# VectorE's order in slot 0 and around the block norm: feed-forward chunks ahead of the rotary products, the norm's steps apart

## The chip, the core and the metric

One core of one Trainium2 chip. The metric is the device time of one execution in microseconds. Five engines run their own instruction streams and meet at semaphores: PE (TensorE), DVE (VectorE), ACT (ScalarE), POOL (GpSimd) and SP (SyncE, which here only issues DMAs).

## The reference

The input x is [4, 1024, 128]. It is layer-normalised to xn, and the result is x + A(xn) + F(xn).

A is a block of retention: a group norm over 16 groups of 8 channels (mean and variance over channels and time), queries and keys normalised to length one, a causal score with a decay per head, an output matrix, a residual; then a second group norm ("block norm" below), two matrices of width 256 with SiLU between them, and a residual.

F is two layers of local attention (8 heads of 64, windows of 64 tokens, each with the window before it):

```python
q = l2norm(q) * qs;  k = l2norm(k) * ksc
q, k = rotary_xpos(q, k)          # q * cos * scale + rotate_half(q) * sin * scale
o = local_attention(q, k, v)
x = x + o @ wo
h = layernorm(shift_token(x)) * lg + lb
a, g = split(h @ w1 + b1)         # 341 each
x = x + (a * gelu(g)) @ w2 + b2
```

## The kernel before, in words

The work is cut into steps of 128 tokens. A step (l, t) is layer l (0 or 1) and token tile t (0 to 7), for all four batches. Within a step there is a slot k for each batch (0 to 3). `run_bodies` (L304) writes the sequence of bodies out by hand: a body has a step `new` whose projections run now, the step before it, `old`, whose attention ends now, and the one before that, `ff`, whose feed-forward runs now. So `ff` is there from new = (0,2) on, and the feed-forward of layer 0 runs under new = (0,2) to (0,7), (1,0) and (1,1), that of layer 1 under (1,2) to (1,7) and in a last body without `new`. Steps of layer 0 end with the retention of all four batches; the block A's own feed-forward runs in slots 0 and 1 of the later steps (`block_tile`).

Each engine runs its own list of such bodies and waits only at semaphores, so the order within an engine's list is fixed by the code. For slot 0 with a feed-forward the lists are:

- **TensorE** (`pe_slot` L1354): transposes of the batch that is two slots back, value matmul into pV, scores, transposes of softmax weights, then the query and key matmul into pQK (L1405), feed-forward chunks 0 and 1 (`pe_hidden` L1454, L1467), transposes of the attention output, in layer 1 the block's output matmuls (L1475), feed-forward chunk 2, and the output projection of the three chunks (`pe_ffn_chunk` L1485, matmuls at L1489) with the weighted values (L1333) between chunks 1 and 2 of it. Each projection chunk waits for `hf_done`, which VectorE gives.
- **ScalarE** (`act_slot` L608): exponential, a table load, Gelu of chunk 0 (L736), the square of pQK (L650), Gelu of chunk 1, an eviction of the attention output (L729), Gelu of chunk 2.
- **VectorE** (`dve_slot` L943, `dve_rotate` L858): row maximum and subtraction for the softmax (L918, L920), chunk 0 of the feed-forward (`dve_hidden` L996, an operation at L1000), the sum of squares (L910), the product with the cosines (`turn_cos`, L867), chunk 1, the product with the sines (`turn_sin`, L867), chunk 2, division of the attention output (`dve_output`, L928 and L930), the feed-forward's end (L1010), the residual of batch 0 (L940).
- **GpSimd** (`pool_slot` L421): from the sum of squares a clamp (L461) and a power (L463), the addition of the two products (L476) and the scaling (L483).

The chunks are counted from 0 in the code and from 1 in the texts: "chunk 2" is `dve_hidden(eng, ff, 1)`, "chunk 3" is `dve_hidden(eng, ff, 2)`. The two "turning products" are `turn_cos` and `turn_sin`, of 128 x 1024 each.

The block norm's statistics are gathered once, at (1,0). VectorE aggregates them ahead of slot 1 (`dve_group_stats(eng, 1)`), TensorE averages them over the groups with a small matmul into pV in slot 2 (`pe_group_norm` L1730), and TensorE's value matmul of slot 3, which writes pV again, waits until VectorE has read the average:

```python
if new == (1, 0) and k == NB - 1:
    eng.wait_ge(gn[1]["dve"], 4)
eng.matmul(pV[:, :], hT[:, k, :], wqkv[:, l, 1024:1536], start=True, stop=True).then_inc(S["v_mm"], 1)
```

VectorE reads it in `dve_group_spread` (L1165), ahead of everything else of slot 3: a copy out of pV (L1169) and three operations of 128 x 4 (L1170 to L1172); GpSimd takes a power of the result (`pool_group_norm` L541) ahead of its own slot 3; and VectorE makes scale and shift from it in `dve_group_scale` (L1174, operations at L1178 to L1180), ahead of everything else of slot 0 of (1,1). ScalarE uses them in `act_block_in` (L791), behind the Gelus of that slot. Each of these small operations is followed by a wait of VectorE for its own semaphore (`group_step`). The first group norm, number 0, uses the same functions at the kernel's start.

Of the kernel before, what the change touches and what calls it, by code (L numbers as in the profile page):

```python
# [13 lines left out]
NB = 4  # L14
# [79 lines left out]
def program(nc, a, out):  # L94
    with ExitStack() as ctx:
# [36 lines left out]
        def c(name, k=0):  # L132
            return col[:, COLS[name] + k:COLS[name] + k + 1]
# [158 lines left out]
        def is_start(step):  # L292
            return step[0] == 0 and is_first(step)
# [564 lines left out]
        def dve_rotate(eng, step, k, weighted, ff=None, normed=None):  # L858


            S, (l, t), n = LS, step, count(step, k)
            qk = pQK[:, :].rearrange("p (g h d) -> p g h d", g=2, h=H)
            rot = pQK[:, :].rearrange("p (g h s d) -> p g h s d", g=2, h=H, s=2)[:, :, :, ::-1, :]
            cos = rope[l][:, t, 0:2, :].unsqueeze(2).broadcast_to([P, 2, H, DH])
            sin = rope[l][:, t, 2:4, :].rearrange("p g (s d) -> p g s d", s=2).unsqueeze(2).broadcast_to([P, 2, H, 2, 32])
            def turn(m, src, by, shape, **sizes):
                eng.tensor_tensor(m.rearrange(shape, g=2, h=H, **sizes), src, by, ALU.mult).then_inc(S["mul_done"], 1)  # L867

            def turn_cos():
                need(eng, S["add_done"], n - 1)  # L870
                need(eng, S["qkn_done"], n - 1)
                turn(m1[:, k % 2, :], qk, cos, "p (g h d) -> p g h d", d=DH)

            def turn_sin():
                need(eng, S["add_done"], n)
                turn(m2[:, :], rot, sin, "p (g h s d) -> p g h s d", s=2, d=32)

            if k == NB - 1 and l == 0:
                dve_retention_qk(eng, t, 0)
                eng.wait_ge(S["sq_done"], n + 1)  # L880
                turn_cos()
                if normed:
                    dve_residual(eng, normed, k)
                dve_place_keys(eng, t, 0)
                turn_sin()
                if weighted:
                    dve_output(eng, weighted[2])
                dve_retention_qk(eng, t, 1)
                return
            if ff:  # L890
                dve_hidden(eng, ff, 0)
            eng.wait_ge(S["sq_done"], n + 1)
            dve_sum_squares(eng, n, k)
            if weighted:
                dve_output(eng, weighted[2])
            if k == NB - 1 and l == 1 and normed:
                dve_ln(eng, normed)
            if k == 0 and is_start(step):
                dve_group_stats(eng, 0)
            turn_cos()  # L900
            if k == NB - 1 and l == 1 and normed:
                dve_ln_apply(eng, normed)
            if ff:
                dve_hidden(eng, ff, 1)
            turn_sin()

        def dve_sum_squares(eng, n, k):
# [5 lines left out]
        def dve_scores(eng, b, n):  # L913

            S = LS
            eng.wait_ge(S["s_mm"], n + 1)
            sc = pS[:, :].rearrange("p (h n) -> p h n", h=H)
            eng.tensor_reduce(mx[:, :], sc, AX.X, ALU.max).then_inc(S["mx_done"], 1)  # L918
            eng.wait_ge(S["mx_done"], n + 1)
            eng.tensor_tensor(pr[:, b % 2, :, :], sc, mx[:, :].unsqueeze(2).broadcast_to([P, H, P]),  # L920
                              ALU.subtract).then_inc(S["sub_done"], 1)
# [21 lines left out]
        def dve_slot(eng, new, old, ff, k):  # L943
            retain = k == NB - 1 and new and new[0] == 0
            retained = old and k == 0 and old[0] == 0
            if retained:
                dve_retention_out(eng, old[1])
            if ff and k == 0 and not is_scaled_early(ff):
                dve_ln_apply(eng, ff)
            if retained:  # L950
                dve_retention_stats(eng, old[1])
            turned = at(new, old, k - 2)
            if turned:
                dve_scores(eng, turned[1], turned[2])
            if k > 0 and old and not retain:
                dve_residual(eng, old, k)
            weighted = at(new, old, k - 3)
            if k == 0 and ff:
                if new:
                    dve_rotate(eng, new, 0, None, ff)  # L960
                else:
                    dve_hidden(eng, ff, 0)
                    dve_hidden(eng, ff, 1)
                dve_hidden(eng, ff, 2)
                if weighted:
                    dve_output(eng, weighted[2])
                dve_ffn_out(eng, ff)
            elif new:
                dve_rotate(eng, new, k, weighted, normed=old)
            elif weighted:  # L970
                dve_output(eng, weighted[2])
            if k == 0 and old and new:
                if ff:
                    eng.wait_ge(LS["x2_done"], step_count(ff) + 1)
                dve_residual(eng, old, 0)
            if ff and ff[0] == 1 and k == 1:
                dve_final(eng, ff[1])
# [18 lines left out]
        def dve_hidden(eng, step, k):  # L996
            S, l, ct = LS, step[0], step_count(step)
            m, pag = CHUNKS[k][1], ffn_banks[k]
            eng.wait_ge(S["gelu_done"], NC * ct + k + 1)
            eng.scalar_tensor_tensor(out=hf[0:m, k, :], in0=pag[0:m, 0:512], scalar=b1e[0:m, l, 0, k:k + 1],  # L1000
                                     in1=gg[0:m, k % 2, :], op0=ALU.add, op1=ALU.mult).then_inc(S["hf_done"], 1)
# [149 lines left out]
        def group_step(eng, k, value, ins):  # L1151

            ins.then_inc(gn[k]["dve"], 1)
            eng.wait_ge(gn[k]["dve"], value)

        def dve_group_stats(eng, k):

            for b in range(NB):
                eng.bn_aggr(cmv[:, b, :], cbst[k][:, b, :, :]).then_inc(gn[k]["agg"], 1)
            eng.wait_ge(gn[k]["agg"], NB)  # L1160
            group_step(eng, k, 1, eng.tensor_copy(cst2[:, 0, :], cmv[:, :, 0]))
            group_step(eng, k, 2, eng.tensor_tensor(cst2[:, 1, :], cmv[:, :, 0], cmv[:, :, 0], ALU.mult))
            group_step(eng, k, 3, eng.tensor_tensor(cst2[:, 1, :], cst2[:, 1, :], cmv[:, :, 1], ALU.add))

        def dve_group_spread(eng, k):  # L1165

            g = gn[k]
            eng.wait_ge(g["mm"], 1)
            group_step(eng, k, 4, eng.tensor_copy(gst[:, :, :], (pS, pV)[k][:, 0:2 * NB].rearrange("p (s b) -> p s b", s=2)))  # L1169
            group_step(eng, k, 5, eng.tensor_tensor(gtmp[:, 1, :], gst[:, 0, :], gst[:, 0, :], ALU.mult))  # L1170
            group_step(eng, k, 6, eng.tensor_tensor(gtmp[:, 0, :], gst[:, 1, :], gtmp[:, 1, :], ALU.subtract))
            eng.tensor_scalar(gtmp[:, 0, :], gtmp[:, 0, :], EPS, None, ALU.add).then_inc(g["var"], 1)  # L1172
# [11 lines left out]
        def _(eng):  # L1184
# [50 lines left out]
            def body(new, old, ff):  # L1235
                for k in slots(new):
                    if new and is_start(new):
                        if k == 0:
                            input_stats()
                            eng.wait_ge(rope_done, 6)  # L1240
                        if k == 2:
                            dve_group_scale(eng, 0, c("ng"), c("nb"))
                    if k == 0 and new == (1, 0):
                        eng.wait_ge(rope_done, 6 * DEPTH)
                    if new == (1, 0) and k == 1:
                        eng.wait_ge(A["cs"], NB * NT)
                        dve_group_stats(eng, 1)
                    if new == (1, 0) and k == NB - 1:
                        dve_group_spread(eng, 1)
                    if new == (1, 1) and k == 0:  # L1250
                        dve_group_scale(eng, 1, c("fg"), c("fb"))
                    dve_slot(eng, new, old, ff, k)
                    if k == 0 and new and is_start(new):
                        dve_group_spread(eng, 0)
                    if k == 1 and new and is_start(new):
                        bias_into_ffn()
                    if k == 2 and new and is_start(new):
                        gain_into_ffn()
                if new and new[0] == 0:
                    dve_retention(eng, new[1], old)  # L1260
# [551 lines left out]
```

## Time and profile before

| what | us |
|---|---|
| median of 3 runs | 919.24 |
| lowest and highest run | 918.93, 920.19 |
| the profiled execution, its own time | 919.0 |
| its span in the trace | 917.2 |
| busy: TensorE, VectorE, GpSimd, ScalarE | 859.2, 647.3, 599.6, 556.1 |

All times of the trace are counted from the start of the span. A chain row is start, duration, engine, tile, line; a timeline row is start, duration, engine, line, operation, output and inputs, count, and in brackets the idle time before it and what ended it. Matmul rows overlap, as matmuls are pipelined.

### The profile page before, as it was taken

What the parts mean: (1) busy time and instruction counts of PE and PEld (TensorE: products, weight loads), DVE (VectorE), ACT (ScalarE), POOL (GpSimd) and SP (SyncE); (2) the same over time, 40 slices, a digit from 0 to 9 for tenths busy, and PEclk for the clock granted to TensorE, in tenths of its full rate; (3) what the DMA queues carried; (4) which work ended last, traced back from release to release, by engine and by line L of the source; (5) the groups of instructions that cost most, each with busy time, mean ns of one, the idle gap of its engine ahead of it and who ended that gap; (6) DMA issues with size and microseconds to landing.
All of it is one profiled execution on the core that took longest, in us unless ns stands there. A gap on an engine that the chain in (4) does not pass through costs nothing.

```text
span 917.2 us, 26458 instructions
## 1 busy us (share of the span) xinstructions
PE 859.2 (94%) x10918; PEld 585.2 (64%) x10918; DVE 647.3 (71%) x1119; ACT 556.1 (61%) x1109; POOL 599.6 (65%) x471
## 2 busy tenths in 40 slices
PE   1778999999999999999999989999999999999998
PEld 0446675776757767577676656666665757575756
DVE  4886766867767767677686776768585858685854
ACT  0365565766657567566676547575757575766663
POOL 4585758866676667666585664858585767667641
PEclk9899999999999999999999999999999999999999
DMA  9310211202112111020120211213131312131201
GB/s 297 72 39 19 46 23 33 51 18 41 30 21 56 21 30 42 17 53 17 36 48 16 44 40 27 55 27 76 27 80 24 79 25 73 32 73 25 53 1 36
DMA packets 127811, 41.82 MB, mean 46 GB/s; under 512 B 103715, under 2 KB 126925, under 8 KB 127565
## 3 DMA queue, kind: packets, MB, share of 16 engines
q1 hardware_dynamic: 122516, 38.82, 18.8%
q10 hardware_dynamic: 5177, 1.31, 0.7%
q8 instruction: 88, 1.44, 0.7%
q14 instruction: 30, 0.25, 0.1%
HBM read 9.70 MB, written 2.10 MB: 13 GB/s over the span
## 4 chain that ended last, share of the span: by engine, by line
PE 70%; DVE 16%; issue 6%; ACT 5%; POOL 2%; DMA 1%; SPq 0%; POOLq 0%; DVEq 0%; ACTq 0%
PE pQK L1405 9%; PE pT L1274 6%; PE pS L1333 6%; PE pT L1317 5%; PE pS L1306 5%; PE pV L1372 5%; DVE m L867 4%; PE pM L1489 4%; PE pM L1351 4%; PE pQK L1722 4%; PE pT L1467 3%; DVE hn L993 2%; PE pS L1293 2%; PE pM L1345 2%; PE pV L1351 2%
## 5 line engine op out<-in xcount | busy, mean ns | idle before, releaser
L463 POOL TENSOR_TENSOR rn<-rn,half_neg 128x16 f32<-128x16 f32 x64 | 187.4, 2929 | 5.3
L476 POOL TENSOR_TENSOR m<-m 128x1024 f32<-128x1024 f32 x64 | 150.8, 2356 | 0.1
L1405 PE MATMUL pQK<-wqkv,hT 128*128 128x512 f32 x256 | 123.0, 603 | 5.7 <-DVE m L867 5.7
L483 POOL TENSOR_TENSOR qkn<-m,rn 128x1024 f32<-128x1024 f32 x64 | 121.7, 1902 | 4.4
L461 POOL TENSOR_SCALAR rn<-ss 128x16 f32<-128x16 f32 x64 | 16.3, 254 | 158.4 <-DVE ss L910 157.1
L918 DVE TENSOR_REDUCE mx<-pS 128x8 f32<-128x1024 f32 x64 | 77.9, 1217 | 55.1 <-PE pS L1306 55.0
L687 ACT ACTIVATE prT<-pT 128x1024 f32<-128x1024 f32 x64 | 65.5, 1024 | 67.9 <-PE pT L1317 67.7
L650 ACT ACTIVATE sq<-pQK 128x1024 f32<-128x1024 f32 x64 | 65.4, 1022 | 35.2 <-PE pQK L1405 35.0
L681 ACT ACTIVATE kT<-pT 128x512 f32<-128x512 f32 x64 | 38.2, 597 | 72.2 <-PE pT L1274 72.2
L910 DVE TENSOR_REDUCE ss<-sq 128x16 f32<-128x1024 f32 x64 | 77.5, 1212 | 4.7 <-ACT sq L650 4.6
L722 ACT ACTIVATE pr<-pr 128x1024 f32<-128x1024 f32 x64 | 67.3, 1052 | 22.2 <-DVE pr L920 22.2
L920 DVE TENSOR_TENSOR pr<-pS,mx 128x1024 f32<-128x1024 f32 x64 | 78.4, 1225 | 2.2
L867 DVE TENSOR_TENSOR m<-pQK,rope 128x1024 f32<-128x1024 f32 x64 | 76.3, 1216 | 0.0
L867 DVE TENSOR_TENSOR m<-pQK,tab 128x1024 f32<-128x1024 f32 x64 | 76.2, 1212 | 0.0
L1333 PEld LDWEIGHTS pS<-vmix,prT 128*64 128x64 f32 x1024 | 64.5, 137 | 18.4 <-issue 13.8
L1274 PE MATMUL pT<-cst,qkn 128*128 128x128 f32 x512 | 69.5, 279 | 4.3 <-issue 3.4
L1333 PE MATMUL pS<-vmix,prT 128*64 128x65 f32 x1024 | 73.3, 225 | 0.0
L1333 PE MATMUL pS<-vown,prT 128*64 128x65 f32 x1024 | 73.3, 225 | 0.0
L1372 PE MATMUL pV<-wqkv,hT 128*128 128x512 f32 x128 | 67.3, 608 | 5.7 <-DVE gst L1169 2.7
L1405 PEld LDWEIGHTS pQK<-wqkv,hT 128*128 128x128 f32 x256 | 44.8, 192 | 41.4 <-issue 31.6
L1317 PE MATMUL pT<-cst,pr 128*128 128x128 f32 x512 | 70.0, 280 | 0.0
L1306 PE MATMUL pS<-kT,qT 64*64 64x128 f32 x2048 | 67.9, 271 | 0.0
(228 smaller groups left out, 1855.1 us busy)
## 6 DMA issues: line engine op xcount, KB each, us to landing
vmix<-vown SPq DMA_DIRECT2D x124, 128.0 KB, 2.8
kT<-kT SPq DMA_DIRECT2D x60, 128.0 KB, 2.7
x<-in_L_attn_x SPq DMA_DIRECT2D x4, 512.0 KB, 9.6
hT<-xnT SPq DMA_DIRECT2D x64, 32.0 KB, 1.9
xs<-in_L_attn_x SPq DMA_DIRECT2D x8, 256.0 KB, 3.1
hT<-x2T SPq DMA_DIRECT2D x64, 32.0 KB, 1.9
out<-aqkT SPq DMA_DIRECT2D x7, 256.0 KB, 2.2
wqkv<-in_L_ffn_wqkv SPq DMA_DIRECT2D x2, 768.0 KB, 10.0
```

The source lines that it names most:

```text
L463: eng.tensor_tensor(rn[:, k % 2, :], rn[:, k % 2, :], half_neg[:, 0:2 * H], ALU.pow).then_inc(S["rn_done"], 1)
L476: eng.tensor_tensor(m1[:, k % 2, :], m1[:, k % 2, :], m2[:, :], ALU.add).then_inc(S["add_done"], 1)
L483: eng.tensor_tensor(qkn[:, k % 2, :].rearrange("p (h d) -> p h d", d=DH), m1[:, k % 2, :].rearrange("p (h d) -> p h d", d=DH), rn[:, k % 2 ...
L867: eng.tensor_tensor(m.rearrange(shape, g=2, h=H, **sizes), src, by, ALU.mult).then_inc(S["mul_done"], 1)
L918: eng.tensor_reduce(mx[:, :], sc, AX.X, ALU.max).then_inc(S["mx_done"], 1)
L920: eng.tensor_tensor(pr[:, b % 2, :, :], sc, mx[:, :].unsqueeze(2).broadcast_to([P, H, P]), ALU.subtract).then_inc(S["sub_done"], 1)
L1274: mm = eng.transpose(pT[:, j * P:(j + 1) * P], qkn[:, b % 2, j * P:(j + 1) * P], ident)
L1306: mm = eng.matmul(pS[64 * w:64 * w + 64, col0:col0 + P], qT[r, j, 64 * w:64 * w + 64], keys, start=False, stop=True, skip_group_check=True)
L1317: mm = eng.transpose(pT[:, j * P:(j + 1) * P], pr[:, b % 2, j, :], ident)
L1333: mm = eng.matmul(pS[64 * w:64 * w + 64, col0:col0 + DH + 1], prT[:, i, 64 * w:64 * w + 64], (vown if w else vmix)[b][:, 2 * j + g, :], st ...
L1372: eng.matmul(pV[:, :], hT[:, k, :], wqkv[:, l, 1024:1536], start=True, stop=True).then_inc(S["v_mm"], 1)
L1405: mm = eng.matmul(pQK[:, g * 512:(g + 1) * 512], hT[:, k, :], wqkv[:, l, g * 512:(g + 1) * 512], start=True, stop=True)
```

## The change

Three edits, all in VectorE's list:

- In slot 0 with a feed-forward, chunk 2 goes ahead of the product with the cosines, and chunk 3 goes between the two products (it was behind both). In the last body, which has no `new`, the order stays.
- The copy of the block norm's average is taken out of `dve_group_spread` into `dve_group_fetch`; for the block norm it is made in slot 2 of (1,0), ahead of the products, and no longer at the start of slot 3. For the first group norm it stays right ahead of the spread.
- For the block norm, the rest of the spread goes from ahead of slot 3 of (1,0) to behind that slot's row maximum and subtraction, and the scale goes from ahead of slot 0 of (1,1) to behind that slot's row maximum and subtraction.

```diff
@@ -897,11 +897,15 @@
                 dve_ln(eng, normed)
             if k == 0 and is_start(step):
                 dve_group_stats(eng, 0)
+            if ff:
+                dve_hidden(eng, ff, 1)
+            if step == (1, 0) and k == 2:
+                dve_group_fetch(eng, 1)
             turn_cos()
             if k == NB - 1 and l == 1 and normed:
                 dve_ln_apply(eng, normed)
             if ff:
-                dve_hidden(eng, ff, 1)
+                dve_hidden(eng, ff, 2)
             turn_sin()
 
         def dve_sum_squares(eng, n, k):
@@ -952,6 +956,10 @@
             turned = at(new, old, k - 2)
             if turned:
                 dve_scores(eng, turned[1], turned[2])
+            if new == (1, 0) and k == NB - 1:
+                dve_group_spread(eng, 1)
+            if new == (1, 1) and k == 0:
+                dve_group_scale(eng, 1, c("fg"), c("fb"))
             if k > 0 and old and not retain:
                 dve_residual(eng, old, k)
             weighted = at(new, old, k - 3)
@@ -961,7 +969,7 @@
                 else:
                     dve_hidden(eng, ff, 0)
                     dve_hidden(eng, ff, 1)
-                dve_hidden(eng, ff, 2)
+                    dve_hidden(eng, ff, 2)
                 if weighted:
                     dve_output(eng, weighted[2])
                 dve_ffn_out(eng, ff)
@@ -1162,11 +1170,14 @@
+        def dve_group_fetch(eng, k):
+
+            eng.wait_ge(gn[k]["mm"], 1)
+            group_step(eng, k, 4, eng.tensor_copy(gst[:, :, :], (pS, pV)[k][:, 0:2 * NB].rearrange("p (s b) -> p s b", s=2)))
+
         def dve_group_spread(eng, k):
 
             g = gn[k]
-            eng.wait_ge(g["mm"], 1)
-            group_step(eng, k, 4, eng.tensor_copy(gst[:, :, :], (pS, pV)[k][:, 0:2 * NB].rearrange("p (s b) -> p s b", s=2)))
...
@@ -1245,12 +1256,9 @@
                     if new == (1, 0) and k == 1:
                         eng.wait_ge(A["cs"], NB * NT)
                         dve_group_stats(eng, 1)
-                    if new == (1, 0) and k == NB - 1:
-                        dve_group_spread(eng, 1)
-                    if new == (1, 1) and k == 0:
-                        dve_group_scale(eng, 1, c("fg"), c("fb"))
                     dve_slot(eng, new, old, ff, k)
                     if k == 0 and new and is_start(new):
+                        dve_group_fetch(eng, 0)
                         dve_group_spread(eng, 0)
```

## Rows read from the trace of the kernel before

**Rows 1.** The page's chain that ended last: shares of the span by engine.
```profile
PE 70%; DVE 16%; issue 6%; ACT 5%; POOL 2%; DMA 1%; SPq 0%; POOLq 0%; DVEq 0%; ACTq 0%
```

**Rows 2.** The chain in order of time, step (0,3), slot 0: start, us, what.
```profile
206.61 1.22 DVE m L867
207.82 0.67 DVE hidden L1000
208.54 1.13 PE pM L1489 x2
```

**Rows 3.** The timeline of the same slot.
```profile
205.33 0.69 ACT L736 ACTIVATE gg<-pS,b1e 128x512 f32<-128x512 f32 x1
...
207.15 1.02 PE L1489 MATMUL pM<-hidden,w 128*128 128x512 f32 x2
207.35 0.68 ACT L736 ACTIVATE gg<-pT,b1e 85x512 f32<-85x512 f32 x1 [0.85 <-PE pT L1467]
...
210.66 2.36 POOL L476 TENSOR_TENSOR m<-m 128x1024 f32<-128x1024 f32 x1
```

**Rows 4.** Who waited for VectorE's chunks (L1000): us, times, whole span.
```profile
  PE pM L1489: 2.9, 8
```

**Rows 5.** The timeline of slot 0 of a step of layer 1.
```profile
648.56 1.88 PE L1489 MATMUL pM<-hidden,w 128*128 128x512 f32 x4
...
648.76 0.68 ACT L736 ACTIVATE gg<-pT,b1e 85x512 f32<-85x512 f32 x1 [1.83 <-PE pT L1467]
...
650.44 2.36 POOL L476 TENSOR_TENSOR m<-m 128x1024 f32<-128x1024 f32 x1
```

**Rows 6.** GpSimd's timeline: the clamp of slot 1, layer 0, then layer 1.
```profile
221.26 0.25 POOL L461 TENSOR_SCALAR rn<-ss 128x16 f32<-128x16 f32 x1 [6.26 <-DVE ss L910]
...
616.50 0.25 POOL L461 TENSOR_SCALAR rn<-ss 128x16 f32<-128x16 f32 x1 [8.97 <-DVE ss L910]
```

**Rows 7.** The timelines of VectorE, GpSimd and TensorE at (1,0), slots 2 to 3.
```profile
526.29 0.69 DVE L930 TENSOR_TENSOR o<-pS,rec 128x512 f32<-128x512 f32 x1
...
529.16 0.15 DVE L1169 COPY gst<-pV 128x8 f32<-128x8 f32 x1
...
529.55 2.28 DVE L1171 TENSOR_TENSOR gtmp<-gst,gtmp 128x4 f32<-128x4 f32 x1
...
529.46 2.35 POOL L476 TENSOR_TENSOR m<-m 128x1024 f32<-128x1024 f32 x1
531.88 1.90 POOL L483 TENSOR_TENSOR qkn<-m,rn 128x1024 f32<-128x1024 f32 x1
...
529.47 1.66 PE L1372 MATMUL pV<-wqkv,hT 128*128 128x512 f32 x2 [2.67 <-DVE gst L1169]
```

**Rows 8.** The chain at (1,0), slot 3, and in an undisturbed slot of layer 1.
```profile
534.86 1.72 PE pQK L1405 x4
...
537.51 0.04 DVE xr L940
...
625.75 0.86 PE pV L1372 x2
...
629.29 1.72 PE pQK L1405 x4
```

**Rows 9.** Windows: busy PE, PEld, DVE, ACT, POOL, granted clock, DMA share, GB/s.
```profile
529.40:533.50 4.10, 4.04 (x40) 2.22 (x41) 2.58 (x4) 0.60 (x1) 4.02 (x3) 0.58 0.08 20
...
207.00:210.00 3.00, 2.64 (x18) 0.89 (x18) 3.00 (x4) 2.17 (x3) 2.92 (x3) 1.00 0.00 0
```

**Rows 10.** VectorE's timeline at the kernel's start: the first group norm's last spread step.
```profile
44.50 1.76 DVE L1172 TENSOR_SCALAR gtmp<-gtmp 128x4 f32<-128x4 f32 x1
```

**Rows 11.** VectorE's timeline at (1,1), slot 0.
```profile
544.87 0.22 DVE L1178 TENSOR_SCALAR gsc<-grs,col 128x4 f32<-128x4 f32 x1
...
545.59 1.23 DVE L918 TENSOR_REDUCE mx<-pS 128x8 f32<-128x1024 f32 x1
...
551.28 0.75 DVE L1000 SCALAR_TENSOR_TENSOR hidden<-pT,b1e,gg 128x512 f32<-128x512 f32 x1 [3.21 <-ACT gg L736]
```

## Prediction

> **What bounds the kernel now.** I read the page's chain of waits first, to see whose time the span is: TensorE holds 70% of it and VectorE 16% [rows 1]. So a VectorE order can gain only where TensorE stands still for it. Then I looked in the chain, in order of time, for VectorE pieces between TensorE pieces, and in the timeline for what each engine did there.
>
> Three places show. The first is slot 0 of every step in which the feed-forward of layer 0 runs. The chain there goes from the first turning product straight into feed-forward chunk 2 on VectorE and from that into TensorE's second half of the output projection [rows 2]. Chunk 2 had its Gelu at 205.33+0.69 = 206.02, before the first turning product began [rows 2, 3]: it only stands in line behind it. TensorE's wait for it comes in 8 steps, 2.9 us in all [rows 4]: the steps (0,2) to (0,7), (1,0) and (1,1). In slot 0 of (1,2) to (1,7) it is not there: four matmuls of the projection run in one piece [rows 5], since TensorE has the block's own output matmuls to do before.
>
> The second is one stall at (1,0), slots 2 to 3: TensorE waits 2.67 us for the copy of block norm's average out of pV, which VectorE makes behind both turning products [rows 7], and then runs at a granted clock of 0.58, so partly at 1.2 GHz, for some microseconds [rows 9]. The third is the start of (1,1), where the three small steps of the scale stand on the path ahead of the row maximum [rows 11].
>
> **Chunk 2 ahead of the first product.** Chunk 2 starts where the first product started, at 206.61, and ends at about 207.35 (0.74 as now). TensorE starts the first chunk's projection at 207.15 and two such matmuls take 0.86 of its time (four take 1.88, two 1.02) [rows 3, 5]. So the second could start at 208.01 with its input 0.6 us ready, instead of 208.54 [rows 2]: 0.53 us saved per step, 8 times, **4.24 us**. The 0.36 a step that the wait list shows is the same gap without the pipelined end.
>
> Does it last? From 208.54 the chain is TensorE alone to slot 3, where ScalarE and GpSimd carry it through the retention. Everything that these wait for follows from TensorE's matmuls in the same slots, so it moves with them. I cost the downstream at nothing for that reason; the rival below prices its failure.
>
> **Chunk 3 ahead of the second product.** In those 8 steps its Gelu ends at 207.35+0.68 = 208.03 [rows 3]; VectorE reaches it at about 208.45, without a wait. The second product then starts 0.66 later than now, ends at about 210.3, and GpSimd, which adds the two products, starts at 210.66 anyway, behind its power [rows 3]. From (1,2) on, 6 steps, the Gelu ends at 648.76+0.68 = 649.44 [rows 5], half a microsecond after VectorE gets there; the second product ends at about 651.35, 1.3 us later, and GpSimd's add starts at 651.4 instead of 650.44 [rows 5]. GpSimd then has 6.26 us (a step of layer 0) or 8.97 us (one of layer 1) of idle before the next sum of squares reaches it [rows 6], so its results are still early for TensorE, and the next slot's query and key matmuls come later still. Cost: nothing; the cover is that idle time, and without it the cost would be the delay itself. TensorE gains nothing from chunk 3, for it does the weighted values first. Behind the second product VectorE divides the output, whose matmuls end at about the same time.
>
> **The average read at slot 2.** The copy moves from 529.16 to the end of the output division, where the products began: 526.29+0.69, less the usual overlap, 526.90. TensorE's value matmul started 0.31 after the copy, so it comes at 527.21 instead of 529.47 [rows 7]: 2.26 saved, with 0.4 of idle left, as TensorE was done at 526.80. From the value matmul to the query and key matmul it took 534.86−529.47 = 5.39; in an undisturbed slot 629.29−625.75 = 3.54 [rows 7, 8]. That is another 1.85 if the clock stays up: 4.11 together. The copy and its own wait put the products back by 0.2, which GpSimd's power covers.
>
> **The spread behind the row maximum.** What is left of it, three small operations, now meets GpSimd. GpSimd's add of 529.46 keeps its time; VectorE is through the row maximum and its subtraction at about 531.8. The rows show VectorE's little SBUF operations held by that add and by the scale behind it: 2.28 us until the add's end [rows 7], 1.76 at the start of the kernel until the scale's [rows 10]. I take the second pattern: two of the three get through around 531.9, the third at the scale's end, 531.88+1.90 = 533.8 [rows 7]. The residual of batch 3, which is on the path, would be wanted at 537.51−4.11 = 533.40 [rows 8], so it is late by 0.45. Bounds: nothing, if all slip through, and 0.85, if all come behind the scale. GpSimd's power for block norm starts behind the spread, at about 533.9; what GpSimd does next, the layer norm of that step, hangs on the same residual by way of TensorE's transposes and VectorE's statistics, so it isn't kept waiting: free.
>
> **The scale behind the row maximum.** The row maximum of (1,1) starts 545.59−544.87 = 0.72 earlier [rows 11], and with it exponential and Gelu. The three steps fall into the 3.2 us in which VectorE waits for that Gelu [rows 11]; behind GpSimd's add and scale again they might end up to 0.3 late. I take 0.72, bounds 0.4 and 0.72. ScalarE needs the scale only behind the last Gelu.
>
> **Sum.** 4.24 + 4.11 − 0.45 + 0.72 = 8.6 us. The profiled execution took 919.0 (span 917.2), so 910.4; the median is 0.24 above it: **910.6**. A difference of 0.2%, 1.8 us, is about what a measurement of this kernel can tell from none.
>
> **Weighed against a page.** The rows have the small operations pass beside GpSimd's long power (the scale's at 544.87 took 0.22) and held only by its wide add and scale [rows 10, 11]. The Trainium skill, page "SBUF — State Buffer", section "Who interferes with whom", says that whichever of the two engines starts first has the shared pair of ports for the whole instruction and that the other is fully blocked, and names VectorE operations with two SBUF inputs and tensor_scalar. By that rule, each of the spread's steps can meet a whole instruction: the third rival.
>
> **Rivals.**
> 1. *The gap moves on* (0.07): TensorE starts chunk 2 sooner and waits as long at the end of each layer 0 step, on ScalarE or GpSimd. Against it: the chain is solid TensorE behind the gap. Only the last two places gain, 4.38: 914.9.
> 2. *The clock falls all the same* (0.07): 0.4 us of idle stay at (1,0). The 1.85 is not won: 912.5. Against it: over 207 to 210, gap included, the granted clock is 1.00 [rows 9].
> 3. *GpSimd blocks every step* (0.05): 0.85 for 0.45 at the spread and 0.3 at the scale: 911.3.
> 4. *Slower* (0.03): the second turning product becomes the bound. It is late by 0.66 in 8 steps and 1.3 in 6, 13 us; if GpSimd's add and scale were already the last thing that TensorE waits for, this would be paid and the 4.24 not won: 919.2+13.1−4.4 = 928. It decides once GpSimd's idle of 6.26 and 8.97 is gone, which the rows don't show.
> 5. *Nothing* (0.03): the same TensorE places are held by another wait, so that less than 1.8 us is left.
>
> **How the numbers follow.** The forecast has the remaining 0.75; alone it reaches from 909.5 (no wait at the spread, and the runs' own scatter) to 911.5. The range takes in rivals 2 and 3 and half of the 4.24 lost: 909.2 to 913.5, which leaves out rivals 1, 4 and 5, about 0.13. Faster 0.94, same 0.03, slower 0.03.
>
> **What would show it.** Right: TensorE's wait for chunk 2 gone from the wait list, the projection's four matmuls in one piece at each of the 8 steps; the wait for the copy down from 2.7 to 0.4 and the granted clock at 1.00 behind it; the spread's last step lengthened to some 1.8 us and batch 3's residual right behind it; the row maximum of (1,1) right behind the turning product; GpSimd's add in layer 1 waiting about 1 us for VectorE. Wrong: a new TensorE idle named after VectorE's products or GpSimd's scale, or slot 0 of layer 0 shortened by less than 0.5 us from its first Gelu to the residual behind it.

## The result, and the profile after

The changed kernel took 911.0 us (median of 4 runs, 907.27 to 911.71) against 919.72 for the kernel before (4 runs, 918.93 to 920.66): a ratio of 0.9896, 95% interval 0.9875 to 0.9917. The forecast was 910.6 us. The profiled execution took 911.7 with a span of 909.9, 7.3 shorter than before.

The page's chain has moved from VectorE to TensorE, as [rows 1] compared with this:

```profile
PE 80%; DVE 10%; issue 4%; POOL 2%; ACT 2%; DMA 1%; SPq 0%; POOLq 0%; DVEq 0%; ACTq 0%
```

Slot 0 of (0,3) in the timeline, the same slot as [rows 2, 3]:

```profile
208.86 0.74 DVE L1008 SCALAR_TENSOR_TENSOR hidden<-pS,b1e,gg 128x512 f32<-128x512 f32 x1
209.40 1.88 PE L1497 MATMUL pM<-hidden,w 128*128 128x512 f32 x4
...
210.65 0.74 DVE L1008 SCALAR_TENSOR_TENSOR hidden<-pT,b1e,gg 85x512 f32<-85x512 f32 x1
...
212.29 1.13 PE L1497 MATMUL pM<-hidden,w 85*128 85x512 f32 x2
```

Four matmuls of the projection now stand in one row, where before the second pair stood apart. The last pair of the kernel before:

```profile
210.68 1.12 PE L1489 MATMUL pM<-hidden,w 85*128 85x512 f32 x2
```

From the first pair to the last it takes 212.29−209.40 = 2.89; before it took 210.68−207.15 = 3.53. So the slot is 0.64 shorter. The list of who waited for the chunks (us, times; L1497 is the projection) has TensorE's own row of 2.9 us in 8 waits [rows 4] gone; what is left at L1497 are weight loads, which run beside matmuls:

```profile
  PEld pT L1475: 2.6, 9
  PEld pM L1497: 1.9, 8
  PE pT L1475: 0.6, 1
```

At (1,0), slots 2 to 3, the timelines of VectorE, TensorE and GpSimd, to be held against [rows 7]:

```profile
519.11 1.96 PE L1413 MATMUL pQK<-wqkv,hT 128*128 128x512 f32 x4
...
524.17 0.15 DVE L1176 COPY gst<-pV 128x8 f32<-128x8 f32 x1
...
529.27 1.89 DVE L1181 TENSOR_TENSOR gtmp<-gst 128x4 f32<-128x4 f32 x1
531.19 0.16 DVE L1182 TENSOR_TENSOR gtmp<-gst,gtmp 128x4 f32<-128x4 f32 x1
531.39 0.17 DVE L1183 TENSOR_SCALAR gtmp<-gtmp 128x4 f32<-128x4 f32 x1
531.47 0.29 DVE L944 TENSOR_TENSOR xr<-pM,xnT 128x128 f32<-128x128 f32 x1
...
524.48 1.10 PE L1380 MATMUL pV<-wqkv,hT 128*128 128x512 f32 x2 [0.41 <-DVE gst L1176]
...
528.09 1.88 PE L1413 MATMUL pQK<-wqkv,hT 128*128 128x512 f32 x4
...
529.24 1.90 POOL L483 TENSOR_TENSOR qkn<-m,rn 128x1024 f32<-128x1024 f32 x1
```

TensorE's wait for the copy is 0.41 instead of 2.67, and the windows (columns as in [rows 9]) show the clock at its full 2.4 GHz behind it, where it was 0.58:

```profile
524.00:528.00 4.00, 3.59 (x51) 2.55 (x51) 3.82 (x5) 1.51 (x4) 3.97 (x2) 1.00 0.20 50
```

At (1,1) the row maximum follows the turning product, and the scale falls into the wait for the Gelu [rows 11]:

```profile
537.70 1.22 DVE L867 TENSOR_TENSOR m<-pQK,tab 128x1024 f32<-128x1024 f32 x1
538.83 1.22 DVE L922 TENSOR_REDUCE mx<-pS 128x8 f32<-128x1024 f32 x1
...
541.22 0.86 DVE L1189 TENSOR_SCALAR gsc<-grs,col 128x4 f32<-128x4 f32 x1
542.11 0.17 DVE L1190 TENSOR_TENSOR gtmp<-gst,gsc 128x4 f32<-128x4 f32 x1
542.31 1.80 DVE L1191 TENSOR_SCALAR gsh<-gtmp,col 128x4 f32<-128x4 f32 x1
544.59 0.75 DVE L1008 SCALAR_TENSOR_TENSOR hidden<-pT,b1e,gg 128x512 f32<-128x512 f32 x1 [0.48 <-ACT gg L736]
```

**Where the time went.** The table gives, for every kernel of this text, the start of the first Gelu of (0,2), the time from there to that of (1,2), and the two steps between that have little noise: from the Gelu of (1,0) to that of (1,1), and from (1,1) to (1,2). All are read from ScalarE's timeline (L736).

```
kernel                first   (0,2) to (1,2)   (1,0)   (1,1)
before                145.33      451.70       50.22   46.45
changed               147.67      442.05       45.56   45.90
e1 changed again      145.04      441.90       45.40   45.89
e2 chunks only        148.49      445.75       49.53   45.83
e3 norm only          145.77      447.07       46.17   46.46
e4 spread with copy   146.89      441.99       44.97   45.89
e5 chunk 2 only       145.45      444.47       45.83   46.11
e6 chunk 3 only       144.12      447.89       46.18   46.45
e7 chunks late        145.96      455.92       47.32   47.59
e8 copy moved only    146.60      442.90       46.82   45.83
```

Between these Gelus the changed kernel is 9.65 faster. Its profiled execution lost 2.34 ahead of them, in two steps that the change doesn't touch: together −7.3, the difference of the spans. Of the 2.34, 1.62 come from a fall of TensorE's clock in step (0,1), told in the last section. Every later step of layer 1 takes 47.25 in both kernels. Of the 9.65, slot 0 gives 8 times 0.64, that is 5.1. Step (1,0) gives another 4.0: the wait for the copy, from the query and key matmul of slot 2 (pQK in the rows) to the value matmul of slot 3 (pV), 529.47−521.83 = 7.64 before and 524.48−519.11 = 5.37 now (2.27); from there to the next query and key matmul, 5.23 and 3.61 (1.62, the clock); from that to the residual, 2.81 and 3.38 (a loss of 0.57, the spread); and from the turning product to the row maximum, 1.85 and 1.13 (0.72). The rows of the kernel before that these rest on, beside [rows 7, 8, 11]:

```profile
521.83 1.96 PE L1405 MATMUL pQK<-wqkv,hT 128*128 128x512 f32 x4
...
534.70 1.88 PE L1405 MATMUL pQK<-wqkv,hT 128*128 128x512 f32 x4
...
537.51 0.29 DVE L940 TENSOR_TENSOR xr<-pM,xnT 128x128 f32<-128x128 f32 x1 [1.54 <-PE pM L1351]
...
543.74 1.22 DVE L867 TENSOR_TENSOR m<-pQK,tab 128x1024 f32<-128x1024 f32 x1
```

The remaining half microsecond is the sum of differences of both signs between layer 0's steps. In (0,3), which is 1.26 shorter instead of 0.64, the rest arises in the retention part, where TensorE's stops differ from profile to profile.

### The profile page after: what moved, and what is told of

Read it like the earlier page. It is cut to its first block, busy times and chain, and to the rows that moved or that the text cites. A ratio compares the mean times of both kernels' runs of the same rounds, so it can differ in the third digit from the quotient of the medians.

```text
span 909.9 us, 26458 instructions
## 1 busy us (share of the span) xinstructions
PE 858.7 (94%) x10918; PEld 587.4 (65%) x10918; DVE 649.7 (71%) x1119; ACT 556.2 (61%) x1109; POOL 600.1 (66%) x471
## 4 chain that ended last, share of the span: by engine, by line
PE 80%; DVE 10%; issue 4%; POOL 2%; ACT 2%; DMA 1%; SPq 0%; POOLq 0%; DVEq 0%
PE pQK L1413 11%; PE pT L1325 6%; PE pT L1282 6%; PE pT L1475 6%; PE pS L1341 6%; PE pS L1314 5%; PE pV L1380 5%; PE pM L1497 5%; PE pM L1359 4%; PE pQK L1730 4%; DVE m L867 3%; PE pS L1475 3%; PE pS L1301 2%; PE pM L1353 2%; PE pV L1359 2%
## 5 line engine op out<-in xcount | busy, mean ns | idle before, releaser
L1341 PEld LDWEIGHTS pS<-vmix,prT 128*64 128x64 f32 x1024 | 64.5, 137 | 18.4 <-issue 13.8
```

The costliest lines, as they stand in the source:

```text
L1341: mm = eng.matmul(pS[64 * w:64 * w + 64, col0:col0 + DH + 1], prT[:, i, 64 * w:64 * w + 64], (vown if w else vmix)[b][:, 2 * j + g, :], st ...
```

## The experiments

**e1: the changed kernel again**, on one chip with e2 to e4. No edit.

> The changed kernel once more, to share a chip with the parts. Theory (each place pays for itself): slot 0 shorter by 0.63 us in 8 steps (5.0) and 4.0 at the block norm, 9.0 in all, so a ratio of about 0.990; the profile from the first Gelu of (0,2) to that of (1,2) shorter by 9 to 10 us, and the first two steps, which the change leaves alone, anywhere within 2.5 us of those of before. Rival (the start belongs to the change): the first two steps are again 2.3 us longer than before.

Measured: 910.59 us against 919.16, ratio 0.9900 (0.9885 to 0.9915). From Gelu to Gelu 9.8 shorter than before, and the first steps 0.3 shorter: the 2.3 that the first profile lost there are not the change's. Over the ten profiles the first Gelu of (0,2) stands anywhere between 144.12 and 148.49.

**e2: the chunks alone.**

```diff
-            if step == (1, 0) and k == 2:
-                dve_group_fetch(eng, 1)
             turn_cos()
...
-            if new == (1, 0) and k == NB - 1:
-                dve_group_spread(eng, 1)
-            if new == (1, 1) and k == 0:
-                dve_group_scale(eng, 1, c("fg"), c("fb"))
...
+                    if new == (1, 0) and k == NB - 1:
+                        dve_group_fetch(eng, 1)
+                    if new == (1, 0) and k == NB - 1:
+                        dve_group_spread(eng, 1)
+                    if new == (1, 1) and k == 0:
+                        dve_group_scale(eng, 1, c("fg"), c("fb"))
                     dve_slot(eng, new, old, ff, k)
```

> Chunks 2 and 3 ahead of the products; block norm as before. Theory: 8 times 0.63 us = 5.0 us faster (about 914.5), TensorE's four projection matmuls in one piece, and the stall at (1,0), 2.7 us, there again with its low clock. Rival (the gap moves on to the end of the step): under 2 us faster.

Measured: 914.32 us, ratio 0.9941 (0.9928 to 0.9953), 4.8 faster than before. The stall and the low clock are there again, in TensorE's timeline:

```profile
527.35 2.05 PE L1380 MATMUL pV<-wqkv,hT 128*128 128x512 f32 x2 [2.67 <-DVE gst L1170]
```

and in the window behind it:

```profile
527.30:531.40 4.10, 4.05 (x40) 2.21 (x41) 2.64 (x4) 0.60 (x1) 4.02 (x3) 0.59 0.02 5
```

The slot's gain stays to the end of the steps ((1,1) takes 45.83 instead of 46.45); the rival that the gap moves on falls.

**e3: the block norm alone.** The chunks go back to their old places.

```diff
-            if ff:
-                dve_hidden(eng, ff, 1)
...
             turn_cos()
...
             if ff:
-                dve_hidden(eng, ff, 2)
+                dve_hidden(eng, ff, 1)
             turn_sin()
...
-                    dve_hidden(eng, ff, 2)
+                dve_hidden(eng, ff, 2)
```

> Block norm's copy, spread and scale at their new places; chunks as before. Theory: 4.0 us faster (about 915.5): 2.26 of the wait, 1.65 of the clock, 0.72 of the scale, less 0.57 at the residual behind the spread. Rival (the clock falls all the same): 2.4 us faster and a granted clock below 1 behind the copy.

Measured: 915.28 us, ratio 0.9957 (0.9943 to 0.9972), 3.9 faster than before, with a granted clock of 1.00 behind the copy. The rival that the clock falls all the same falls here: the stretch from the value matmul to the next query and key matmul takes 3.60 to 3.61 in all eight profiles in which TensorE waits 0.41. 4.8 and 3.9 add to 8.7; both together gave 8.6 on this chip: the parts add.

**e4: the spread right behind the copy**, in slot 2.

```diff
             if step == (1, 0) and k == 2:
                 dve_group_fetch(eng, 1)
+                dve_group_spread(eng, 1)
             turn_cos()
...
-            if new == (1, 0) and k == NB - 1:
-                dve_group_spread(eng, 1)
```

> The changed kernel, but with the three spread steps right behind the copy, in slot 2 of (1,0), while GpSimd is in its power of 128x16. Theory (GpSimd's long power doesn't hold VectorE, only its wide add and scale do): the three steps take 0.16 to 0.2 each, the residual of batch 3 comes 2.8 us behind the query and key matmul instead of 3.4, and the whole is 0.5 to 0.6 us faster than the changed kernel. Rival (any GpSimd instruction holds the ports to its end): the first step lasts some 2 us, to the end of the power, the products and the row maximum come that much later, and the residual comes later than in the changed kernel: 1 to 2 us slower than it.

Measured: 909.88 us, ratio to before 0.9894 (0.9877 to 0.9911). Against the changed kernel's 910.59 that is too little to tell by the times; the trace tells what happens at this place. The timelines of VectorE and GpSimd at (1,0):

```profile
524.12 0.16 DVE L1180 TENSOR_TENSOR gtmp<-gst 128x4 f32<-128x4 f32 x1
524.32 0.16 DVE L1181 TENSOR_TENSOR gtmp<-gst,gtmp 128x4 f32<-128x4 f32 x1
524.51 0.17 DVE L1182 TENSOR_SCALAR gtmp<-gtmp 128x4 f32<-128x4 f32 x1
...
530.65 0.29 DVE L945 TENSOR_TENSOR xr<-pM,xnT 128x128 f32<-128x128 f32 x1 [1.31 <-PE pM L1358]
...
523.60 2.93 POOL L463 TENSOR_TENSOR rn<-rn,half_neg 128x16 f32<-128x16 f32 x1
```

All three steps pass in 0.16 to 0.17 in the middle of GpSimd's power of 2.93, and VectorE is idle ahead of the residual again, which comes 530.65−527.84 = 2.81 behind the query and key matmul, as before the change. Step (1,0) takes 44.97 instead of the 45.40 of e1. From Gelu to Gelu it takes 441.99, e1 441.90: over the whole kernel a gain of this size is not shown.

**e5: chunk 2 alone.** Chunk 3 goes back behind both products; this run and the next three had another chip, on which the kernel before took 917.88.

```diff
-            if ff:
-                dve_hidden(eng, ff, 2)
             turn_sin()
...
-                    dve_hidden(eng, ff, 2)
+                dve_hidden(eng, ff, 2)
```

> The changed kernel, but chunk 3 behind both products as before; chunk 2 stays ahead of the first. Theory (all of the slot's gain is chunk 2's): the same time as the changed kernel within 0.2%, slot 0 shorter by 0.63 us as there, and GpSimd's add in layer 1 no longer waits for the second product. Rival (chunk 3 has a share): slower than the changed kernel by a few tenths of a us in each of 8 steps, 2 to 4 us, with TensorE waiting for chunk 3 at the projection's last pair.

Measured: 911.68 us, ratio 0.9929 (0.9907 to 0.9950). The times leave both open, as the interval overlaps the changed kernel's; the trace decides for a share. Step (1,1) takes 46.11, between 45.90 and 46.45, and the timeline of slot 0 of (0,4) shows a wait that is in neither kernel:

```profile
265.65 1.88 PE L1495 MATMUL pM<-hidden,w 128*128 128x512 f32 x4
...
268.03 0.74 DVE L1006 SCALAR_TENSOR_TENSOR hidden<-pT,b1e,gg 85x512 f32<-85x512 f32 x1
...
268.82 1.12 PE L1495 MATMUL pM<-hidden,w 85*128 85x512 f32 x2 [0.21 <-DVE hidden L1006]
```

The list of who waited has it 7 times, 1.5 us in all. Once chunk 2 is early, TensorE is done with the weighted values before a chunk 3 that stands behind both products. So of the 0.55 that the change takes off step (1,1), chunk 2 gives 0.34 and chunk 3 the other 0.21. My theory, that chunk 3 gives none, failed, and the rival's mechanism is what the trace shows. Its size was 2 to 4 us: 8 times 0.21 are 1.7, and from Gelu to Gelu e5 takes 444.47, 2.4 to 2.6 more than the changed kernel in its two profiles.

**e6: chunk 3 alone.** Chunk 2 goes back behind the first product, chunk 3 stays ahead of the second.

```diff
-            if ff:
-                dve_hidden(eng, ff, 1)
...
             turn_cos()
...
             if ff:
+                dve_hidden(eng, ff, 1)
                 dve_hidden(eng, ff, 2)
             turn_sin()
```

> The changed kernel, but chunk 2 behind the first product as before, and chunk 3 right behind it ahead of the second product. Theory: the gap in the projection is back (0.36 us of wait in 8 steps), so 5.0 us slower than the changed kernel: about 915.5. Rival (chunk 3 carries the gain): within 2 us of the changed kernel.

Measured: 914.05 us, ratio 0.9957 (0.9939 to 0.9975), the same ratio as the block norm alone. TensorE's wait for chunk 2 is back, 2.8 us in 8 waits, and (1,1) takes 46.45 as before. The interval lies clear of the changed kernel's in e1 (0.9885 to 0.9915), so the rival falls: chunk 3 gives nothing while chunk 2 is late.

**e7: both chunks late**, behind both products.

```diff
-            if ff:
-                dve_hidden(eng, ff, 1)
...
             turn_cos()
...
+            turn_sin()
             if ff:
-                dve_hidden(eng, ff, 2)
-            turn_sin()
+                dve_hidden(eng, ff, 1)
...
-                    dve_hidden(eng, ff, 2)
+                dve_hidden(eng, ff, 2)
```

> The changed kernel, but both chunks behind both products. Theory (TensorE follows chunk 2 one for one once it is late): chunk 2 comes 1.14 us later than before, so in 8 steps slot 0 is 1.14 us longer than before (9.1 us), and in the 6 steps of layer 1, where chunk 2 had some 0.5 us to spare, 0.6 us longer (3.6): about 12.7 us slower than before, less the 4.0 of the block norm: 928. Rival (other waits hide behind it): less than 5 us slower than before.

Measured: 927.75 us, ratio 1.0106 (1.0076 to 1.0137), 9.9 slower than before. Step (1,1) takes 1.14 more than before. From its first pair to its second the projection takes 212.62−210.10 = 2.52 in slot 0 of (0,3), 1.13 more than before [rows 2, 3]: TensorE follows chunk 2 one for one. Each step of layer 1 takes 48.03 instead of 47.25, 0.78 more, as against the 0.6 expected. TensorE's rows, slot 0 of (0,3) and of a step of layer 1:

```profile
210.10 1.02 PE L1495 MATMUL pM<-hidden,w 128*128 128x512 f32 x2
212.62 1.12 PE L1495 MATMUL pM<-hidden,w 128*128 128x512 f32 x2 [1.50 <-DVE hidden L1006]
...
655.73 1.12 PE L1495 MATMUL pM<-hidden,w 128*128 128x512 f32 x2 [0.51 <-DVE hidden L1006]
```

8 times 1.14 and 6 times 0.78 are 13.8; less the 4.0 of the block norm that leaves 9.8, where 9.9 were measured. The rival, that other waits hide behind it, falls.

**e8: of the block norm only the copy moved**; spread and scale stay ahead of the row maxima.

```diff
-            if new == (1, 0) and k == NB - 1:
-                dve_group_spread(eng, 1)
-            if new == (1, 1) and k == 0:
-                dve_group_scale(eng, 1, c("fg"), c("fb"))
...
+                    if new == (1, 0) and k == NB - 1:
+                        dve_group_spread(eng, 1)
+                    if new == (1, 1) and k == 0:
+                        dve_group_scale(eng, 1, c("fg"), c("fb"))
                     dve_slot(eng, new, old, ff, k)
```

> Chunks as in the changed kernel; of the block norm only the copy is moved, spread and scale stay ahead of the row maxima of slot 3 of (1,0) and slot 0 of (1,1). Theory: the copy carries the stall and the clock (3.9 us). The spread, ahead of the row maximum, meets GpSimd's add and waits some 2.4 us for its end, so that row maximum and subtraction end about 2.8 us later, 1 us behind the time at which the residual is wanted: about 0.5 us more lost there than in the changed kernel, and the 0.72 of the scale not won. 1.2 us slower than the changed kernel. Rival (the scores are what the path waits for): over 2.5 us slower.

Measured: 911.68 us, ratio 0.9932 (0.9909 to 0.9955). Step (1,0) takes 46.82, 1.26 more than in the changed kernel. The timelines of VectorE and TensorE:

```profile
525.41 2.35 DVE L1178 TENSOR_TENSOR gtmp<-gst,gtmp 128x4 f32<-128x4 f32 x1
...
530.26 0.28 DVE L944 TENSOR_TENSOR xr<-pM,xnT 128x128 f32<-128x128 f32 x1
...
530.60 0.24 PE L1341 MATMUL pS<-vmix,prT 128*64 128x65 f32 x1 [1.15 <-DVE pr L924]
```

The second spread step is held to the end of GpSimd's add; row maximum and subtraction come late, the residual stands 530.26−526.67 = 3.59 behind the query and key matmul (3.38 in the changed kernel), and TensorE waits 1.15 for the subtraction ahead of the weighted values. That last wait I had not expected; it delays the layer norm's sums further (from the residual to GpSimd's layer norm 3.90 instead of 3.56). The 0.21 at the residual, these 0.34 and the 0.72 of the scale make the 1.26. The times alone leave theory and rival open, as the interval overlaps the changed kernel's; the step speaks for the theory. So the spread was better behind the row maximum than ahead of it, and better still with the copy (e4).

## Why the prediction was right

The sum was 8.6 us and 8.7 were measured. That they come so close is partly luck. By the trace the terms add to 5.1 + 3.9 − 0.57 + 0.72, about 9.1: the chunks brought 0.9 more than forecast, the block norm 0.3 less, and the runs of the changed kernel alone scatter from 907.27 to 911.71. The places and their waits are what the runs bear out. Term by term:

- **Chunk 2 ahead of the first product**, 0.53 a step forecast: the slot gained 0.64. The 0.53 was the gap within the first two pairs alone; a pair that starts after a wait also showed 1.13 instead of 1.02 in its row. Over 8 steps it was 5.1, where the term said 4.24.
- **That it lasts**, costed at nothing: right. e2 kept 4.8, and e7 lost 1.14 in (1,1) for a chunk 2 that came 1.14 later.
- **Chunk 3 ahead of the second product**, forecast at nothing: half wrong. "TensorE gains nothing from chunk 3, for it does the weighted values first" failed: I compared chunk 3 with TensorE's old times. Worked with the new ones, the last pair would come at 208.01+0.86+1.08 (the values' time) = 209.95, while a chunk 3 in its old place ends at 210.27. So part of the 0.64 needs chunk 3 as well (e5: 0.21 a step), and alone it gives none (e6). Chunk 2 without it gave 0.34 a step, 2.7 in all, less than the 4.24 forecast for it.
- **The cost of the second product's delay**, nothing: right. In layer 1 GpSimd's add waits for it, 0.97 where I forecast about 1, and the steps stay at 47.25:

```profile
644.12 2.36 POOL L476 TENSOR_TENSOR m<-m 128x1024 f32<-128x1024 f32 x1 [0.97 <-DVE m L867]
```

- **The copy**, 4.11: measured 2.27 for the wait (forecast 2.26) and 1.62 for the clock (1.85), 3.9 together. I had taken the query and key matmul's time from the chain's modelled start; between timeline rows it is 1.62.
- **The spread**, a loss of 0.45 with bounds 0 and 0.85: 0.57. The pattern was the other bound's: the first step came 0.03 behind the start of GpSimd's scale and all three ended behind it. As the third step's end sets the residual in both patterns, the difference was small. In e1, the same code, one step got through ahead of the scale and the second was held; the residual came 3.24 behind the query and key matmul, a loss of 0.43:

```profile
526.65 0.15 DVE L1181 TENSOR_TENSOR gtmp<-gst 128x4 f32<-128x4 f32 x1
526.84 1.75 DVE L1182 TENSOR_TENSOR gtmp<-gst,gtmp 128x4 f32<-128x4 f32 x1
```

- **The scale**, 0.72: measured 0.72 at the row maximum. It was held by GpSimd's add and its scale, 0.86 and 1.80, and ended at 544.11, 0.48 ahead of chunk 1. Chunk 1 started 0.77 behind the start of its Gelu instead of 0.70; why is open. The 0.07 shows in step (1,1), 45.90 as against 45.83 in e2 and e8, where the scale stays ahead of the row maximum.

Of the rivals, that GpSimd blocks every step is the one that came nearest. It is true of the wide add and scale in the changed kernel, e1, e3 and e8, and not true of the power (e4). The Trainium skill's page "SBUF — State Buffer", section "Who interferes with whom", gives the rule that a VectorE operation with two SBUF inputs is fully blocked by a GpSimd instruction that started first and reads SBUF; the 1.89 and the 2.35, both of steps with two inputs in SBUF, agree with it. The two such steps that passed in 0.16 within a power of 2.93 don't, and there the measurement decides.

## What to carry to other kernels

Look on the chain for an engine's operation that was ready early and only stands in line, and move it ahead of work whose consumer has idle time; here 0.74 of VectorE work moved past 1.2 gave 0.34, eight times, and 0.55 to 0.64 with the next chunk moved as well. When a wait is taken away, work out the next step of the waiting engine with its new times, for the next input in line may be late by these though it was early by the old ones. Small operations of VectorE are cheap only where GpSimd is not in a wide one: the same three took 0.6 us or 2.3 from the first's start to the last's end, according to where they stood.

## What the runs showed of the hardware

A stop of TensorE costs a second time through the clock, but not always. In step (0,1), slot 1, which no kernel here changes, TensorE waits for a residual, 2.12 or 2.13 us in all ten profiles. Two of them, the changed kernel's and e6's:

```profile
95.67 1.10 PE L1380 MATMUL pV<-wqkv,hT 128*128 128x512 f32 x2 [2.13 <-DVE xr L944]
```

```profile
93.76 1.10 PE L1379 MATMUL pV<-wqkv,hT 128*128 128x512 f32 x2 [2.13 <-DVE xr L943]
```

Behind it the changed kernel's profile has a granted clock of 0.59, that of e6 1.00:

```profile
96.70:100.90 4.20, 4.20 (x50) 3.80 (x50) 2.01 (x2) 0.84 (x2) 3.10 (x2) 0.59 0.34 62
```

```profile
94.80:97.40 2.60, 2.60 (x50) 2.35 (x50) 1.23 (x1) 0.86 (x2) 2.52 (x2) 1.00 0.20 33
```

From the value matmul to the query and key matmul it took 100.90−95.67 = 5.23 in the one and 97.37−93.76 = 3.61 in the other, the same two figures as at (1,0) before and after the change: 1.62 for a fall of the clock. Over the ten profiles this stretch took 5.17 to 5.23 in six (changed, e1 to e4, e8) and 3.61 in four (before, e5 to e7). At (1,0) the clock fell in both profiles with the wait of 2.67 (before and e2) and in none of the eight with 0.41. Whether it falls in every execution of the kernel before is not shown. What decides it was not tried, nor how much of the 4.4 us over which the runs of the changed kernel scatter comes from it.
